# Reordering VectorE work in the front, moving LN1 row sums by one quarter, and splitting the last half product

## The edit

In the front, VectorE takes the second product (`first_takes(1)`) and copies tile 2 to `A1T` ahead of the statistics of tile 4, which come after the rounding of tile 3; the statistics of tile 5 come ahead of the rounding of tile 4. GpSimd centres context groups 13 to 15 one tile earlier, and the product of chunk 1 and tile 2 waits for its context group by group. The row sums of LN1 tiles 8 to 11 are computed one quarter of a tile later. The last half product is made in two parts of 256 columns, in two PSUM banks, each with its own take and store.

```diff
-            for j in range(2):
-                store_half(ALL - 1, 1, slice(j * W, (j + 1) * W), after_take(ALL - 1, "X21", j))
+            store_half(ALL - 1, 1, slice(0, W), after_take(ALL - 1, "X21", 0))
+            for part in range(2):
+                c = W + part * (W // 2)
+                store_half(ALL - 1, 1, slice(c, c + W // 2), after_take(ALL - 1, "X21", 1) + part)
             sp.wait_ge(out_stored[0], 16 * MT)
-            sp.wait_ge(out_stored[1], 16 * (MT + 3))
+            sp.wait_ge(out_stored[1], 16 * (MT + 4))
...
-            beside_tile = {1: (8,), 2: (9, 10, 11), 3: (12,), 4: (13, 14, 15)}
+            beside_tile = {1: (8,), 2: (9, 10, 11), 3: (12, 13, 14, 15)}
...
-                granular = m == 0 or (b == 0 and c < 2 and end - first < KT)
+                granular = m == 0 or (b == 0 and c < 2 and end - first < KT) or (C, m) == (1, 2)
...
-                for t in range(HU):
-                    for h in range(2):
-                        last = nc.tensor.matmul(bank, moved[:, h, t], rhs[:, t, j * W:(j + 1) * W],
-                                                start=(t == 0 and h == 0), stop=(t == HU - 1 and h == 1))
-                last.then_inc(s_ready, 1)
+                parts = 2 if (n, j) == (ALL * NOP - 1, 1) else 1
+                w = W // parts
+                for part in range(parts):
+                    if part:
+                        bank = bank_of(i, 4, 1)
+                        pe.wait_ge(s_taken, after_take(i, "U3", 1))
+                    for t in range(HU):
+                        for h in range(2):
+                            last = nc.tensor.matmul(bank[:, 0:w], moved[:, h, t],
+                                                    rhs[:, t, j * W + part * w:j * W + (part + 1) * w],
+                                                    start=(t == 0 and h == 0), stop=(t == HU - 1 and h == 1))
+                    last.then_inc(s_ready, 1)
...
             tile_round(2)
             stats_of(3)
-            stats_of(4)
-            put_tile(2)
             first_takes(1)
             betas(2)
+            put_tile(2)
             tile_round(3)
+            stats_of(4)
+            stats_of(5)
             tile_round(4)
-            stats_of(5)
             betas(3)
             stats_of(6)
             betas(4)
...
+                    if (m, q) in BETA_AT:
+                        L = BETA_AT[m, q]
+                        row_beta(L, L - MT, L % 2)
                     for L, c in LN1_AT[m][q]:
                         u_round(L, c, L % 2, L - MT)
-                        if c == NC - 1 and L < 12:
-                            row_beta(L, L - MT, L % 2)
...
+            BETA_AT = {(4, 2): 8, (5, 0): 9, (5, 2): 10, (6, 0): 11}
...
-            take_21(ALL - 1)
+            def take_last(j, part, parts):
+
+                w, i = W // parts, ALL - 1
+                dve.wait_ge(s_added, after_add(i, "X21", j))
+                dve.wait_ge(s_ready, ready(i, 6, j) + part)
+                c = j * W + part * w
+                xs = X[:, tile_of(i, 1), c:c + w]
+                bank = bank_of(i, 4, 1) if part else bank_of(i, 6, j)
+                nc.vector.scalar_tensor_tensor(xs, bank[:, 0:w], pc(AF), xs,
+                                               ALU.mult, ALU.add).then_inc(s_taken, 1)
+
+            take_last(0, 0, 1)
+            take_last(1, 0, 2)
+            take_last(1, 1, 2)
```

## The computation

```python
def fake_quant(x, scale, zp):
    q = jnp.clip(jnp.round(x / scale + zp), 0.0, 255.0)
    return (q - zp) * scale

def xattn(x1, x2):
    return jnp.matmul(fake_quant(x1, x1_scale, x1_zp), fake_quant(x2, x2_scale, x2_zp))

def ffn(x, kernel, scale):
    x_ei = jnp.concatenate([x[..., :1638], -4.0 * x[..., 1638:]], axis=-1)
    return scale * jnp.einsum('bsi,if->bsf', x_ei, kernel)

x = x + jnp.tanh(g_xattn[0]) * xattn(layernorm(x), ctx_4096)
x = x + jnp.tanh(g_ffn[0]) * ffn(layernorm(x), L0_ffn_kernel, L0_ffn_scale)
```

## Baseline

| | |
|---|---|
| median of 3 runs | 663.8 us (663.66 to 666.79) |
| the profiled execution's own time | 666.21 us |
| its span in the trace | 664.5 us |
| TensorE busy | 644.5 us (97%) |
| VectorE busy | 470.6 us (71%) |
| ScalarE busy | 292.8 us (44%) |
| GpSimd busy | 184.4 us (28%) |
| chain that ended last | TensorE 80%, DMA 7%, VectorE 6%, issue 3% |
| granted TensorE clock, mean | 0.994 |

### One profiled run, no edit

How to read it: one execution, slowest core, us unless ns; L and a number is a source line. 1 busy time by engine, 2 the same in 40 slices (tenths; PEclk the granted TensorE clock), 3 DMA queues, 4 the chain that set the end, 5 groups by cost and what they waited for, 6 DMA issues and landing times.

```text
span 664.5 us, 8433 instructions
## 1 busy us (share of the span) xinstructions
PE 644.5 (97%) x3078; PEld 296.2 (45%) x3078; DVE 470.6 (71%) x718; ACT 292.8 (44%) x301; POOL 184.4 (28%) x251
## 2 busy tenths in 40 slices
PE   3979999999999999999999999999999999999997
PEld 3534444444444444444444444444444444444443
DVE  5997366997987886667625579959898998655131
ACT  5665693375812145537735193556561311211000
POOL 2377578012423340111001000002242524123121
PEclk9979999999999999999999999999999999999999
DMA  8999971035277979998976363001546677736103
GB/s 308 402 341 263 297 252 69 1 64 108 42 136 207 250 229 238 217 191 206 299 213 161 81 216 122 1 1 32 109 94 115 159 178 125 175 65 173 48 0 127
DMA packets 156922, 104.90 MB, mean 158 GB/s; under 512 B 133840, under 2 KB 133840, under 8 KB 153168
## 3 DMA queue, kind: packets, MB, share of 16 engines
q1 hardware_dynamic: 156736, 104.35, 61.0%
q10 hardware_dynamic: 144, 0.00, 0.0%
HBM read 54.53 MB, written 16.78 MB: 107 GB/s over the span
## 4 chain that ended last, share of the span: by engine, by line
PE 80%; DMA 7%; DVE 6%; issue 3%; SPq 2%; ACT 1%; POOL 0%; DVEq 0%; ACTq 0%; POOLq 0%
PE Y L936 27%; PE Y L1042 23%; PE corr L1042 21%; PE Y L972 8%; DMA A1T<-a 3%; DMA KW<-in_ctx 2%; DVE bn L1115 2%; SPq L373 1%; DMA XT<-hl 1%; SPq L363 1%; DVE X L1236 1%; ACT a L764 1%; DVE X L1226 1%; DVE stage L1376 0%; PE corr L953 0%
## 5 line engine op out<-in xcount | busy, mean ns | idle before, releaser
L936 PE MATMUL Y<-A,A1T 128*128 128x512 bf16 x1024 | 226.6, 382 | 4.2 <-issue 2.9
L936 PEld LDWEIGHTS Y<-A,A1T 128*128 128x128 bf16 x1024 | 100.2, 98 | 128.4 <-issue 7.9
L972 PE MATMUL Y<-KW,XT 128*128 128x512 fp8e4 x512 | 111.0, 379 | 1.3 <-DMA XT<-hl 1.3
L633 POOL TENSOR_TENSOR X<-X,A 128x512 f32<-128x512 f32 x48 | 70.3, 1484 | 134.7 <-DVE A L1450 73.6
L1115 DVE BATCH_NORM_STATS2 bn<-X 128x6 f32<-128x512 f32 x128 | 78.9, 678 | 2.8 <-issue 2.5
L972 PEld LDWEIGHTS Y<-KW,XT 128*128 128x128 f16 x512 | 50.0, 98 | 62.0 <-issue 1.8
L1236 DVE SCALAR_TENSOR_TENSOR X<-Y,par,X 128x512 f32<-128x512 f32 x64 | 47.2, 745 | 29.9 <-PE Y L936 29.7
L719 ACT ACTIVATE A<-cq,par 128x1024 bf16<-128x1024 uint8 x44 | 48.2, 1139 | 18.8 <-PE Y L936 18.2
L1042 PE MATMUL Y<-KW,XT 128*128 128x512 fp8e4 x256 | 56.1, 379 | 0.2 <-DMA XT<-hl 0.2
L714 ACT ACTIVATE cq<-stage,par 128x1024 uint8<-128x1024 f32 x44 | 52.3, 1227 | 6.3 <-DMA stage<-in_ctx 6.2
L589 POOL TENSOR_TENSOR w<-mv,par 128x1 f32<-128x1 f32 x16 | 4.9, 309 | 173.9 <-DVE mv L1119 173.9
(11 more groups left out here) (129 smaller groups left out, 788.6 us busy)
## 6 DMA issues: line engine op xcount, KB each, us to landing
stage<-in_ctx SPq DMA_DIRECT2D x48, 512.0 KB, 6.1
X<-in_x SPq DMA_DIRECT2D x15, 1024.0 KB, 7.3
out<-X SPq DMA_DIRECT2D x14, 1024.0 KB, 5.2
KW<-in_ctx SPq DMA_DIRECT2D x16, 512.0 KB, 9.0
KW<-in_L_ffn_kernel SPq DMA_DIRECT2D x2, 2048.0 KB, 10.5
out<-X SPq DMA_DIRECT2D x3, 512.0 KB, 2.9
X<-in_x SPq DMA_DIRECT2D x2, 512.0 KB, 4.9
A1T<-a SPq DMA_TRANSPOSE x32, 4.5
```

The lines of the kernel that those rows point to most:

```text
L633: gt(xs, xs, u_temp[:, j], ALU.add).then_inc(s_added, 1)
L936: last = nc.tensor.matmul(Y[y % 4][:, :], A1T[:, t, m, :], A2[:, C % 2, t, :], start=(t == 0), stop=(t == KT - 1))
L972: last = nc.tensor.matmul(Y[q % 4][:, :], XT[:, m % 2, t // UK, h, t % UK, :], KW[:, t, q * W:(q + 1) * W], start=(t == 0 and h == 0), sto ...
```

## Measured

The kernel needs nearly the same time, 0.27% less.

| | before | after |
|---|---|---|
| median, 21 runs each, side by side | 664.66 us (663.16 to 667.39) | 662.98 us (662.36 to 664.11) |
| the profiled execution's own time | 666.21 us | 663.05 us |
| its span in the trace | 664.5 us | 661.3 us |
| TensorE busy | 644.5 us | 643.2 us |
| VectorE busy | 470.6 us | 469.8 us |

The ratio of after to before is 0.9973, with a 95% interval of 0.9965 to 0.9981: 1.8 us faster (1.7 us by the two medians), and with less scatter. The two traced executions differ by more, 3.2 us, because the one of before was 1.5 us above the median of its kernel. What the two traces show must therefore be asked of other runs too.

The account below looks back on a forecast made before the run. TensorE, 97% busy, was taken to bound the kernel, leaving its gaps, low clock and tail. Front 0.3 to 2.0, row sums 1 and tail 0.5 gave 1.8 to 3.5 us off 663.8: 660.9 us, range 659.2 to 663.2.

Parts of the forecast that it names:

- The front: Start of the kernel: up to 5.8 us from stop and low clock, cut by what stands behind to 0.3 to 2.0 us.
- the new one: Front, near 49 us: TensorE would stop about 2.3 us, as the next take waits behind the rounding of tile 5.
- the forecast's lower case: Front: if the new stop drops the clock again, some 0.3 us of gain are left.
- the 2.9 us that the low clock cost: Front, behind the old stop: 91 products at granted clock 0.50 take 22.71 us instead of 19.8, 2.9 us lost.
- The lower end: Front gain's low figure: some 0.3 us, where about 2 us are left if the clock holds.
- the next limit: Front: transposing DMA queue already full; tile 7's, issued at 66.58, lands near 73.5 against a use near 75.6.
- The later row sums: Middle: VectorE no longer waits for ScalarE; the transpose TensorE awaits 1.34 us at 299.47 may land in time: 1 us.
- The tail: End of the kernel: smaller last take and smaller store together save 0.5 us.
- The take: Tail: the last take costs 0.75 us at 660.79; half the columns save about 0.3 us.
- the store: Tail: the smaller last store saves perhaps 0.2 us.
- The sum: Whole kernel: 0.3 to 2.0, plus 1, plus 0.5, so 1.8 to 3.5 us off 663.8 us.
- the largest chance: Whole kernel: within 0.5% 0.57, against faster by over 0.5% 0.40 and slower by over 0.5% 0.03.

## Review

### Why the prediction was partly right and partly wrong

The main cause of the measured 1.8 us lies in the row sums and the tail, not in the front. With the old front put back into the kernel after, the time was 662.96 us, and 663.11 us for the kernel after beside it, against 665.29 us before.

- **The front, forecast at 0.3 to 2.0 us and the largest term of the sum: this step failed; it is worth nothing that could be measured.** Its mechanism was read rightly. TensorE's stop of 2.87 us near 37 us goes, and a new one comes near 49 us. The forecast put the new one at 2.3 us, since VectorE's work up to the third take is the same; it was 2.97 us; on the way VectorE waited 0.92 us for TensorE's turning of tile 2, for which the forecast had no term. Behind it the clock falls to 0.50 again, as the forecast's lower case had it.

  What failed is the sum. It took the 2.9 us that the low clock cost in the one traced run as what the kernel before always pays. There the clock was at 0.50 for about 7 us; in three more traces with the old front it was low for about 3 us, about 3 us and not at all, after nearly the same stop. From the turning of tile 2 to the products behind the second column sum (two short products with ones, behind the first product of tile 7) these four took 43.53, 42.28, 42.02 and 41.40 us, and three with the new front, all low for about 3 us, 42.38 to 42.44 us. So against the run that the forecast was read from, the new front is 1.1 us shorter, inside the forecast; against the other three it is 0.1 to 1.0 us longer. The mean granted clock says that this run was the rarer kind: it was 0.994 there, and 0.994 or 0.995 in 7 of 41 other runs of the kernel before and in 2 of 38 runs with the new front.

  The lower end had a slip besides: 5.8 us less 2.3 us of new stop less 2.9 us of low clock is 0.6 us, where 0.3 us stood. The five runs on each side do not exclude a gain of 0.3 us; by their scatter (an estimate) they exclude one of 0.8 us and more.
- **A floor under the front.** The forecast named the transposing DMAs as the next limit, and that held. With the third take moved ahead of the statistics of tile 6 the clock stayed full, but TensorE stopped three times, 4.0 us in all, ahead of tiles 3, 4 and 6. The stops ended 6.7, 7.1 and 9.1 us after the transposes of these tiles were issued, and the transposes took 6.5 to 9.0 us to landing; this front was only 0.3 us shorter. The forecast had looked at tile 7, with 6.9 us to landing; the last stop, the one of 9.1 us after the issue, stood ahead of tile 6.
- **The later row sums, forecast at 1 us: right in size and place, as far as the scatter allows.** Alone they brought the kernel to 663.65 us, with 665.35 us for the kernel before beside it; the measured ratio is 0.9982 (0.9969 to 0.9994), so 1.2 us with an interval of 0.4 to 2.1 us. VectorE's waits for ScalarE's centring ahead of the row sums, 13.8 us between 240 and 300 us in the trace of before, are gone, as forecast. What the forecast missed is that the stop they remove, TensorE's wait for a transposed operand near 299 us, isn't in every run: in three traces with the old row sums it was 1.34, 1.96 and 0 us, in five with the new ones it was absent. So part of the gain is scatter that went: 2.1 us between the lowest and highest of 12 times with the row sums alone, 3.0 and 4.4 us in 12 runs each with only the front or only the tail changed.
- **The tail, forecast at 0.5 us: right mechanism, size too small.** From the start of the last two banks' products to the end 10.03 to 10.09 us pass in five traces with the last product divided, 10.83 to 10.89 us in three without, so 0.8 us. The take gave 0.27 us, as forecast (0.75 to 0.48 us). The term that was mis-sized is the store, put down at 0.2 us: from the end of the last take to the end of the span 2.36 us pass where it was 2.96 us, and the profile's own time from issue to landing is 1.9 us for the stores of 128 KB where it was 2.4 us for 256 KB, so 0.5 to 0.6 us. TensorE paid almost nothing: 13.87 us (12.11 and 1.76) for the last four banks where it was 13.83 us.
- **The sum.** 2.9 us were forecast and 1.8 us came. The tail's 0.8 us leave 1.0 us, and the row sums alone measured 1.2 us, so the two make it up without the front. The parts measured alone sum to 3.2 us (ratios 0.9986, 0.9982 and 0.9984), but the intervals of two of them reach 1.0. Whether the front gives anything to the mean of a kernel with the old row sums, whose runs scatter by 3 us and more, stays open. The time of 662.98 us lay inside the range, and a time within 0.5% had been given the largest chance; but the gain came without its largest term. That it still reached the low end of the sum, 1.8 us, is luck: without the front the sum is 1.5 us, and the tail's surplus stood in for the rest. The forecast also started from 663.8 us, the median of three runs, where the 21 runs gave 664.66 us.

On the store, the Trainium skill, DMA: Bandwidth & Descriptors, section "Anatomy of one DMA — SWDGE (gpsimd) path", gives about 2.0 us fixed and bytes over 436 GB/s for DMAs issued from GpSimd. By that, an estimate for 128 KB less is 0.3 us; this store, issued from SyncE, landed 0.5 us sooner after its issue, so the two differ and the measurement decides.

### What to carry to other kernels

A stop that is taken away is worth only the way to the next wait of the same engine: before it is counted, look in the order of the releasing engine's work for the next thing that will be needed, and then for what lands behind that. One traced run is one draw: a low clock behind a stop, or a stop of an engine on a late DMA, may be in it and not in the next, so a gain read from it should be checked against the kernel's scatter. A last product, take and store cut in halves shortens the end by the smaller take and the smaller store, where the engine that feeds them doesn't get slower.

### What was not expected of the hardware

- After a stop of TensorE of 2.9 to 3.1 us near 37 us, in four traces of kernels with the old front, the granted clock went to 0.50 (the level of 1.2 GHz) for about 7 us, about 3 us twice, or not at all. Behind three shorter stops (1.39, 2.09 and 0.53 us) it stayed at 1.00 in the one trace that has them, that of the kernel after with its third take moved earlier. The Trainium skill, TensorE: Matmul & The Clock Gate, section "What's actually happening", says that the number of slow products at the start differs from run to run of the same kernel. These traces show the like behind a stop in mid-work.
- A take of 256 columns cost VectorE 0.48 us where 512 columns cost 0.75 us: half the columns saved about a third.
- With products of 256 columns in place of 512, TensorE kept its pace: 16 of them took 1.76 us in the chain, 0.110 us each, against 13.81 us for 64 of 512 columns, 0.216 us each.
